# LayerNorm's 1/sqrt(var + eps): from two ScalarE activations to ten VectorE operations

### What does this kernel compute?

```python
def _layernorm(x, axis=-1, eps=1e-5):
    m = jnp.mean(x, axis=axis, keepdims=True)
    v = jnp.var(x, axis=axis, keepdims=True)
    return (x - m) / jnp.sqrt(v + eps)

# attention: 16 heads of 64, causal, output projection w_u, b_u
x = x + _layernorm(_L0_attn_ref(_layernorm(x), w_q, w_k, w_v, w_u, b_u))
# ffn: over t, c = sigmoid(xt@wf.T + c@uf.T + bf) * c
#               + sigmoid(xt@wi.T + c@ui.T + bi) * tanh(xt@wc.T + c@uc.T + bc)
#      then h = tanh(x@wo.T + c_final@uo.T + bo)
x = x + _layernorm(_L0_ffn_ref(_layernorm(x), wf, uf, bf, ...))
```

### What does the change do?

The part of `emit_small_ln_dve` behind the statistics becomes a function of its own, `emit_rsqrt_dve`: an integer first guess and two Newton steps, on 128 x 1 operands. The first stage calls it in place of Ln and Exp; the LayerNorm behind the attention and the one before the recurrence call `emit_small_ln_dve` in place of `emit_small_ln`. In all 352 pairs of Ln and Exp go; each is replaced by 11 VectorE operations, each but the first waiting for the one before.

```diff
+def emit_rsqrt_dve(P, B, par):
+    mv, nm, rs = B["mv"][par], B["nm"][par], B["rs"][par]
     q1, q2 = B["sq1"][par], B["sq2"][par]
...
     P.op("vector", lambda v: v.tensor_scalar(nm[:], mv[:, 0:1], -1.0, None,
                                              ALU.mult), inc="ve")
     P.op("vector", lambda v: v.tensor_single_scalar(
         q1[:], mv[:, 1:2], EPS, ALU.add), inc="ve")
     P.wait("vector", "ve")
     P.op("vector", lambda v: v.tensor_single_scalar(
         q2i, q1i, 1, ALU.arith_shift_right), inc="ve")
     P.wait("vector", "ve")
     P.op("vector", lambda v: v.tensor_scalar(
         q2i, q2i, -1, RSQRT_K, ALU.mult, ALU.add), inc="ve")
     for it in range(2):
         dst = q2 if it == 0 else rs
         P.wait("vector", "ve")
         P.op("vector", lambda v: v.tensor_mul(rs[:], q1[:], q2[:]), inc="ve")
         P.wait("vector", "ve")
         P.op("vector", lambda v: v.tensor_mul(rs[:], rs[:], q2[:]), inc="ve")
         P.wait("vector", "ve")
         P.op("vector", lambda v: v.tensor_scalar(
             rs[:], rs[:], -0.5, 1.5, ALU.mult, ALU.add), inc="ve")
         P.wait("vector", "ve")
         P.op("vector", lambda v, dst=dst: v.tensor_mul(dst[:], q2[:], rs[:]),
              inc="ve" if it == 0 else "ve_rs")
...
@@ emit_ln_tile_bf (first stage)
-    P.op("vector", lambda v: v.tensor_scalar(nm[:], mv[:, 0:1], -1.0, None,
-                                             ALU.mult), inc="ve")
-    P.wait("scalar", "ve")
-    P.op("scalar", lambda sc: sc.activation(rs[:], mv[:, 1:2], AF.Ln,
-                                            bias=B["eps"][:, 0:1]), inc="se")
-    P.wait("scalar", "se")
-    P.op("scalar", lambda sc: sc.activation(rs[:], rs[:], AF.Exp, scale=-0.5),
-         inc="ve_rs")
+    emit_rsqrt_dve(P, B, par4)
@@ emit_attention
-                nm, rs = emit_small_ln(P, B, st,
-                                       lambda po=po: PA[:, po:po + 1024])
+                nm, rs = emit_small_ln_dve(P, B, st,
+                                           lambda po=po: PA[:, po:po + 1024])
@@ emit_ffn
-            nm, rs = emit_small_ln(P, B, par, lambda: B["x1"][:])
+            nm, rs = emit_small_ln_dve(P, B, par, lambda: B["x1"][:])
```

More of the change, by code:

```diff
@@ L229 @@
 RSQRT_K = 0x5f3759df
-def emit_small_ln_dve(P, B, par, src_fn, width=1024):
-    bnb, mv, nm, rs = B["bnb"][par], B["mv"][par], B["nm"][par], B["rs"][par]
+def emit_rsqrt_dve(P, B, par):
+    mv, nm, rs = B["mv"][par], B["nm"][par], B["rs"][par]
     q1, q2 = B["sq1"][par], B["sq2"][par]
@@ L236, in emit_small_ln_dve @@
     q2i = q2.ap().bitcast(I32)
[L238 to L250, removed]
     P.op("vector", lambda v: v.tensor_scalar(nm[:], mv[:, 0:1], -1.0, None,
@@ L273, in emit_small_ln_dve, with stats @@
     return nm, rs
+def emit_small_ln_dve(P, B, par, src_fn, width=1024):
+    bnb, mv = B["bnb"][par], B["mv"][par]
+    def stats(v):
+        src = src_fn()
+        nh = width // 512
+        for i in range(nh - 1):
+            v.bn_stats(bnb[:, 6 * i:6 * (i + 1)], src[:, 512 * i:512 * (i + 1)])
+        i = nh - 1
+        return v.bn_stats(bnb[:, 6 * i:6 * (i + 1)],
+                          src[:, 512 * i:512 * (i + 1)])
+    P.op("vector", stats, inc="ve")
+    P.wait("vector", "ve")
+    P.op("vector", lambda v: v.bn_aggr(mv[:], bnb[:, 0:6 * (width // 512)]),
+         inc="ve")
+    P.wait("vector", "ve")
+    return emit_rsqrt_dve(P, B, par)
 def emit_ln_tile_bf(P, B, src_dram_ap, k, dst_fm, dst_col, slots, pend=None):
```

### Where does the old version spend its time?

How to read it: one execution, slowest core, us unless ns; L and a number is a source line. 1 busy time by engine, 2 the same in 40 slices (tenths; PEclk the granted TensorE clock), 3 DMA queues, 4 the chain that set the end, 5 groups by cost and what they waited for, 6 DMA issues and landing times.

```text
span 6665.2 us, 85130 instructions; the slowest of 8 cores (6589.1 to 6665.2 us)
## 1 busy us (share of the span) xinstructions
PE 4728.1 (71%) x31769; PEld 2987.5 (45%) x31972; DVE 2211.9 (33%) x4162; ACT 1417.0 (21%) x2602; POOL 488.0 (7%) x399
## 2 busy tenths in 40 slices
PE   4878787686868778686878768686843323999954
PEld 2444444444444444444445444444421112888821
DVE  2232324243332324233232423333222233333378
ACT  1121221214031221304132121403100012222210
POOL 3010101011010101001010101101000011000012
PEclk8767677786868788787878778787855555999977
DMA  5020101011010101101010101101012233000044
GB/s 108 1 61 1 60 1 60 17 45 58 3 61 1 61 1 60 45 17 61 1 61 1 60 20 41 58 4 61 1 54 69 69 115 106 14 14 14 8 148 155
DMA packets 95071, 299.15 MB, mean 45 GB/s; under 512 B 14800, under 2 KB 14800, under 8 KB 94672
## 3 DMA queue, kind: packets, MB, share of 16 engines
q1 hardware_dynamic: 90000, 285.30, 13.0%
q0 software_dynamic: 4672, 8.39, 0.8%
HBM read 268.49 MB, written 33.55 MB: 45 GB/s over the span
## 4 chain that ended last, share of the span: by engine, by line
PE 58%; DVE 14%; issue 9%; ACT 8%; DMA 7%; POOL 3%; SPq 1%; DVEq 0%; ACTq 0%; POOLq 0%
PE PA L440 14%; PE PB L457 14%; PE PB L772 5%; PE PB L518 5%; PE PB L761 4%; ACT ex L554 4%; PE PB L483 3%; PE PA L319 3%; PE PA L534 3%; PE PA L651 3%; DVE of L586 2%; POOL x_ L310 1%; PE PA L598 1%; PE PB L319 1%; DMA va<-alns 1%
## 5 line engine op out<-in xcount | busy, mean ns | idle before, releaser
L554 ACT ACTIVATE ex<-PA 128x1024 bf16<-128x1024 f32 (+15 forms) x1024 | 624.0, 624 | 2740.1 <-PE PA L544 2696.3
L440 PE MATMUL PA<-lnf,wk_sb 128*128 128x512 bf16 x4000 | 937.3, 397 | 47.2 <-ACT of L330 42.4
L457 PE MATMUL PB<-wv_sb,lnf 128*128 128x512 bf16 x4016 | 909.7, 387 | 4.6
L440 PEld LDWEIGHTS PA<-lnf,wk_sb 128*128 128x128 bf16 x4096 | 413.9, 101 | 568.7 <-issue 183.6
L518 PE MATMUL PB<-ex,va 128*65 128x256 bf16 (+15 forms) x4096 | 483.8, 243 | 211.6 <-ACT ex L554 138.8
L457 PEld LDWEIGHTS PB<-wv_sb,lnf 128*128 128x128 bf16 x4096 | 407.3, 99 | 504.5 <-issue 91.2
L447 DVE CAST kf<-PA 128x512 bf16<-128x512 f32 x512 | 354.0, 691 | 712.7 <-PE PA L440 712.7
L534 PE MATMUL PA<-qf,kf 128*128 128x256 bf16 (+15 forms) x4096 | 510.2, 254 | 22.1 <-DVE qf L494 22.1
L465 DVE CAST va<-PB 128x1024 bf16<-128x1024 f32 x256 | 314.1, 1227 | 606.2 <-PE PB L457 606.2
L579 DVE CAST rb<-PB 64x1024 bf16<-64x1024 f32 x64 | 77.9, 1217 | 1159.5 <-PE PB L572 1159.5
L319 PE MATMUL PA<-identf,lt 128*128 128x128 f32 x640 | 148.7, 411 | 392.4 <-POOL lt L310 309.1
(11 more groups left out here) (116 smaller groups left out, 5208.3 us busy)
## 6 DMA issues: line engine op xcount, KB each, us to landing
xt<-xg SPq DMA_DIRECT2D x128, 512.0 KB, 4.6
xt<-xm SPq DMA_DIRECT2D x96, 512.0 KB, 4.9
ex<-xg SPq DMA_DIRECT2D x64, 512.0 KB, 4.7
of<-xg SPq DMA_DIRECT2D x64, 512.0 KB, 4.5
va<-alns SPq DMA_DIRECT2D x64, 256.0 KB, 5.4
va<-ln2s SPq DMA_DIRECT2D x32, 512.0 KB, 3.9
alns<-ex SPq DMA_DIRECT2D x32, 256.0 KB, 2.0
ln2s<-va SPq DMA_DIRECT2D x16, 512.0 KB, 3.0
```

The lines of the kernel that those rows point to most:

```text
L440: P.op("tensor", lambda t, dmc=dmc, hp=hp, g4=g4, po=po: t.matmul(PA[:, po:po + 512], wk[:, 1024 * dmc + 128 * hp: 1024 * dmc + 128 * (hp ...
L457: P.op("tensor", lambda t, dmc=dmc, kt=kt, hf=hf, po=po: t.matmul(PB[:, po + 512 * hf: po + 512 * (hf + 1)], lnf[:, 2048 * dmc + 128 * kt: ...
L554: P.op("scalar", lambda s, vs=vs, slot=slot, idx=idx: s.activation(sub3(ex, 1024 * (idx % 2) + vs, [256, 4], [1, 256 - vs]), sub3(PA, slot ...
```

### How fast was the old version?

| | us |
|---|---|
| time, median of 5 runs | 6731.85 (6602.08 to 6809.41) |
| the profiled execution's own time | 6666.75 |
| span of its slowest core (core 4) | 6665.2 |
| TensorE matmul busy | 4728.1 (71%) |
| VectorE busy | 2211.9 (33%) |
| ScalarE busy | 1417.0 (21%) |
| GpSimd busy | 488.0 (7%) |
| ScalarE Ln, Exp of the first stage (288 each) | 85.4, 58.4 |
| ScalarE Ln, Exp of the other two LayerNorms (64 each) | 18.8, 13.0 |
| ScalarE table loads | 2 of 1.3 each |

### Faster or slower?

Run time went up by 9.5%.

The kernel after took 7285.45 us (median of 6 runs, 7232.96 to 7434.19) against 6742.55 us (10 runs, 6602.08 to 6970.59). The ratio is 1.0951, 95% interval 1.0926 to 1.0975: slower by 9.5%. Some executions of every kernel show a lower granted TensorE clock on one die or both and take longer; totals are compared between executions without this, 7233 to 7239 us after against 6602 to 6613 us before, about 630 us apart.

The account below looks back on a forecast made before the run. The prediction took a four-engine loop to bound the first stage before, VectorE after. 544 us less 20, plus 52 behind the attention and 40 before the recurrence, made +616 us: 7280 us, range 7140 to 7450.

Parts of the forecast that it names:

- the main term: First stage: VectorE becomes the limit, a tile costs 4.50 instead of 2.61 us, over 288 tiles 544 us more.
- strongest way to no slowdown: First stage: dependent operations take little more than 0.15 us, tile about 3.4 us; about 6750 us, within 2%, chance 0.03.
- The 20 us given back: First stage: loads of the core's own two tiles now hide behind VectorE's work, returning some 20 us.
- Forecast 52 us: Behind the attention: nm to apply 1.85 us more, second tile delayed about 1.4 us; 3.2 us per entry.
- Forecast 40 us of at most 59: Before the recurrence: 32 serial tiles pay at most 1.85 us each, 59 us; waits for loads absorb part, leaving 40.
- "a little" back: TensorE may get a higher clock after longer pauses, giving a little time back; no size stated.
- the rival: First stage only 230 us more, higher TensorE clock in K projection returns most; about 6750 us, within 2%, chance 0.03.

### Why was the prediction right?

The prediction was 7280 us, range 7140 to 7450, as the sum of a 6665 us run and +616 us. Measured were 7285.45 us in the median and a difference of 630 us. That the median agrees within 6 us is luck: the prediction took the profiled 6666.75 us as its base, which lies 60 us above the fastest runs of the kernel before, and the median of the kernel after lies 50 us above its own fastest. The fair comparison is 616 against 630 us, and that is better than its terms: the first stage came out 41 us and the LayerNorm behind the attention 4 us dearer than forecast, the stage before the recurrence 32 us cheaper. The mechanism of the main term was right.

- **The main cause** of the slowdown: in the first stage (288 tiles) VectorE's time for one tile, with 11 more small operations, ten of which wait for the one before, became the pace of the stage: 4.56 us a tile against 2.61 us for the old loop through four engines. The kernel before with these operations merely added on VectorE, unused, took 7244 us; with the first stage alone put back to ScalarE the kernel took 6659 us against 6600. It is the time that VectorE is held for a tile, not the later arrival of rs: with two tiles' operations interleaved rs came later still after a tile's statistics (some 6 us against 4.5), and yet a tile took only 3.11 us.
- **The price of an operation.** 0.26 us a step was read from the last stage of the kernel before, which already had the arithmetic. One Newton step less, four operations, took 1.06 us off a tile, 0.26 each. The forecast's strongest way to no slowdown, that operations cost little more than their own 0.15 us, did not come.
- **What that price is.** Mostly waiting: with two tiles interleaved two operations fitted into the 0.26 us of one, a tile took 3.11 us, and the kernel 6921 us. The Trainium skill, "VectorE: DVE Perf Modes", section "The DRAIN you can't avoid", says of eight copies that a semaphore after each cost nothing extra; its copies take 0.69 us each. For these 128 x 1 operations of 0.15 us that does not carry over: in the kernel after starts lie 0.25 us apart with a wait for the one before and 0.07 us without, and the measurement decides.
- **The first stage's size.** 544 us less 20 us, 524 in sum, were forecast. Measured were 565 us: 534 in the stage and 31 for the first rs of later entries (84 us more between the projection and the transposes, of which the attention's LayerNorm is 53, by the run with the first stage put back). The 20 us given back did come, and more: VectorE's waits for the loads of the core's own two tiles fell from 4.65 + 1.40 us to 0.55 us in one entry, first before, then after:

```profile
1076.23 0.69 DVE L292 BATCH_NORM_STATS2 bnb<-xt 128x6 f32<-128x512 f32 x1 [4.65 <-DMA xt<-xm]
...
1079.49 0.69 DVE L292 BATCH_NORM_STATS2 bnb<-xt 128x6 f32<-128x512 f32 x1 [1.40 <-DMA xt<-xm]
```

```profile
1150.83 0.69 DVE L297 BATCH_NORM_STATS2 bnb<-xt 128x6 f32<-128x512 f32 x1 [0.55 <-DMA xt<-xm]
...
1155.45 0.70 DVE L297 BATCH_NORM_STATS2 bnb<-xt 128x6 f32<-128x512 f32 x1
```

  In all, by the starts of the applies (means of the entries behind the first, medians of the cores), the last two tiles of an entry stood 3.0 us over the pace of the old loop and 0.9 us over the new pace, so that some 34 us went back. What the forecast mis-sized is the pace on either side. After, a tile takes 4.56 us where the last stage showed 4.50, and 4.62 in the mean, because now and then an operation starts 0.3 instead of 0.1 us behind the one before: about 35 us. Before, the old loop did not hold an entry from its start: the first four steps took 8.9 us, not 4 x 2.61 = 10.4, since the first three tiles have no late copy ahead of their Ln, and the middle ones 2.56 us each: 24 + 9 us. The first entry grew by 14 us less than the others. These are estimates from the traces; they leave 1 us of the 41 open.
- **Behind the attention.** Forecast 52 us, 3.2 us an entry: 1.85 us for the first tile and about 1.4 for the second. Measured 56 us (52.7 + 3.7 with the first stage put back), 3.5 an entry, with both tiles on the path as forecast. One tile's 1.85 us was slightly small: the 2.79 us from nm onward were read up to the next statistics in the last stage, and up to the apply it is 2.95 us here, 2.01 more than before.
- **Before the recurrence.** Forecast 40 us of at most 59, measured 8. This is the one step that failed: the forecast counted the waits for loads as partial cover and overlooked that the late copy stood behind Ln and Exp in ScalarE's queue, so that their removal brings the loads forward. It is read from the rows; no run changed the place of the copy alone. Timeline of that stage before, then after:

```profile
5450.13 1.94 PE L712 MATMUL PA<-identf,lt 128*128 128x128 f32 x8 [9.06 <-POOL lt L705]
...
5453.65 0.20 ACT L223 ACTIVATE rs<-rs 128x1 f32<-128x1 f32 x1
5453.79 1.01 ACT L720 CAST va<-PA 128x1024 bf16<-128x1024 f32 x1
...
5454.88 0.32 SPq L680 DMA_DIRECT2D ln2s<-va  x1
...
5461.49 1.23 DVE L697 TENSOR_TENSOR x_<-xt,va 128x1024 f32<-128x1024 f32 x1 [8.32 <-DMA va<-alns]
```

```profile
6155.05 1.94 PE L710 MATMUL PA<-identf,lt 128*128 128x128 f32 x8 [7.18 <-POOL lt L703]
...
6157.14 1.01 ACT L718 CAST va<-PA 128x1024 bf16<-128x1024 f32 x1 [8.11 <-PE PA L710]
...
6158.22 0.32 SPq L678 DMA_DIRECT2D ln2s<-va  x1
...
6164.28 1.23 DVE L695 TENSOR_TENSOR x_<-xt,va 128x1024 f32<-128x1024 f32 x1 [3.32 <-DMA va<-alns]
```

  Before, the copy began 3.66 us after the transposes' start (5450.13 to 5453.79), behind the next tile's Exp; after, 2.09 us after it. The store and the loads queued behind it move forward by those 1.6 us, once per pair of tiles. Of a pair's two delays the first falls into the wait for the loads (VectorE idles 8.32 us before, 3.32 after), and the earlier loads pay back most of the second. With the first stage put back and only this and the attention's LayerNorm changed, the stage again took 6.5 us more than before. Freeing ScalarE did help here.
- **Contention.** None was expected, since the apply falls under the next tile's statistics. The kernel after agrees: an apply ran from 1122.84 to 1124.03, the first multiplication of two operands began at 1125.17. It hangs on when rs comes: with rs made early by ScalarE and the new operations merely added, the apply slid among them and each tile paid 0.48 us.
- **The clock.** Longer pauses were to give "a little" back. With a first stage of 958 to 1397 us (one Newton step, two tiles interleaved, operations merely added) the K projection took 908 to 916 us in the median of the cores, 920 before: 5 to 12 us. For its 6750 us the rival needed most of 230 us from there.

### What carries over to other kernels?

Price a replacement by the slowest engine of the stage that it lands in: VectorE was busy for 33% of the span, but replacing 0.5 us of ScalarE work by 2.9 us of VectorE work made it the pace of a stage with 288 tiles. Tiny dependent operations cost their start-to-start distance (0.26 us here), not their own time (0.15), and an independent chain beside them is nearly free (with two tiles interleaved a pair took 6.22 us, one tile alone 4.56). Before counting a delay in full, look for what the same change takes out of a queue ahead of the next store or load: the stage with 32 delays of 1.85 us and more grew by 8 us.

### What was not expected of the hardware?

Interleaving two independent chains on VectorE let two 128 x 1 operations run every 0.26 us in place of one, although each waits by semaphore for its own predecessor. And a 128 x 1 multiplication on VectorE can take 0.64 us in place of 0.16 when GpSimd applies a 128 x 1024 tile at that moment, and then ends with the apply. It happened in nearly every tile of the kernel that made rs on ScalarE and did the new operations as well, whose first stage was 114 us longer than that of the kernel after (1397.4 - 1283.0).
